# AdaLN block with attention: the low plane's conversion split by key tile over three engines, and x and output transfers in pieces

## The edit

The conversion of `pT_lo` was one VectorE operation over all 13 blocks in the first ten heads, and after that VectorE for tile 0 and ScalarE for tiles 1 to 3. Now GpSimd converts tiles 0 and 1 and VectorE tiles 2 and 3 in the first ten heads; later GpSimd converts tile 0 and ScalarE tiles 1 to 3; the last head stays whole on VectorE. GpSimd does its tiles after scaling the probabilities and ahead of `half_lo`. In heads 1 to 10, padding blocks are no longer converted. The 512 KB load of the next x becomes four 128 KB loads in slots 2 to 5 of a batch, with a semaphore for each tile, and the 512 KB store of the attention output becomes two 256 KB stores in slots 6 and 7 (for the last batch in slots 2 and 3).

```diff
--- before.py
+++ after.py
@@ -87,6 +87,15 @@
+STORE_FROM = 6
+
+
+def stored_through(batches):
+
+    return 16 + 16 * KT * batches
 
 
 def slot_uses(g):
@@ -238,6 +247,7 @@
     mods_steps = sem("mods_steps")
     constants = sem("constants")
     x_loaded = sem("x_loaded")
+    x_tile_loaded = [sem(f"x_tile_loaded{t}") for t in range(TT)]
     stats_steps = sem("stats_steps")
     stats_ready = sem("stats_ready")
     norm_steps = sem("norm_steps")
@@ -257,8 +267,7 @@
     turned_hi_landed = sem("turned_hi_landed")
     turned_lo_landed = sem("turned_lo_landed")
     pT_hi_ready = sem("pT_hi_ready")
-    pT_lo_ready = sem("pT_lo_ready")
-    pT_lo_rest_ready = sem("pT_lo_rest_ready")
+    pT_lo_ready = [sem("pT_lo_gpsimd"), sem("pT_lo_vector"), sem("pT_lo_scalar")]
     out_summed = sem("out_summed")
     gate_picked = sem("gate_picked")
     out_taken = sem("out_taken")
@@ -280,15 +289,22 @@
 
 
 
-    WHOLE_THROUGH = 10
-
-    def shared_through(heads):
-
-        return max(0, min(heads, HEADS - 1) - WHOLE_THROUGH)
-
-    def is_shared(heads):
-
-        return shared_through(heads) > shared_through(heads - 1)
+    LO_FIRST, LO_LATER, LO_LAST = (0, 0, 1, 1), (0, 2, 2, 2), (1, 1, 1, 1)
+
+    def lo_on(heads):
+        return LO_LAST if heads == HEADS else LO_FIRST if heads <= 10 else LO_LATER
+
+    LO_DONE, so_far = {}, [0, 0, 0]
+    for heads in range(1, HEADS + 1):
+        if heads == HEADS:
+            so_far[1] += 1
+        for j, engine in enumerate(lo_on(heads)):
+            if heads < HEADS:
+                so_far[engine] += 1
+            LO_DONE[heads, j] = so_far[engine]
+
+    def lo_tiles(heads, engine):
+        return [j for j in range(TT) if lo_on(heads)[j] == engine]
 
     def at_keys(j):
 
@@ -353,30 +369,41 @@
             sp.wait_ge(half_hi_ready, g * TT + TT)
             turn(0, turned_hi_landed)
             if g > 0:
-                sp.wait_ge(pT_lo_ready, g)
-                if is_shared(g):
-                    sp.wait_ge(pT_lo_rest_ready, (TT - 1) * shared_through(g))
+                for engine in set(lo_on(g)):
+                    sp.wait_ge(pT_lo_ready[engine], LO_DONE[g, lo_tiles(g, engine)[-1]])
             sp.wait_ge(half_lo_ready, g * TT + TT)
             turn(1, turned_lo_landed)
 
         def store_attention(b, src):
-            sp.wait_ge(out_taken, KT * (b + 2))
-            sp.dma_start(attn_T[b].rearrange("(k p) n -> p k n", p=P), src[:, :, :]).then_inc(out_T_free, 16)
-
-        def load_x(b):
+            for k in range(KT):
+                store_half(b, src, k)
+
+        def store_half(b, src, k):
+            sp.wait_ge(out_taken, KT * (b + 1) + k + 1)
+            sp.dma_start(attn_T[b, k * P:(k + 1) * P, :], src[:, k, :]).then_inc(out_T_free, 16)
+
+        def load_x(b, tiles):
 
             sp.wait_ge(hT_ready, KT * b)
-            sp.dma_start(xin[:, :, :], x[b % B].rearrange("(t p) d -> p t d", p=P)).then_inc(x_loaded, 16)
+            for t in tiles:
+                sp.dma_start(xin[:, t, :], x[b % B, t * P:(t + 1) * P, :]).then_inc(x_tile_loaded[t], 16)
 
         for g in range(HEADS):
             b, h = divmod(g, H)
-            if h == BEHIND:
-                if b > 0:
-                    store_attention(b - 1, out_T)
-                load_x(b + 1)
-                if b == LAST:
-                    sp.wait_ge(out_T_free, 16 * B)
-                    sp.dma_start(h_full[:, :, :], attn_T[0].rearrange("(k p) n -> p k n", p=P)).then_inc(attn_loaded, 16)
+
+
+            if b < LAST:
+                if BEHIND <= h < BEHIND + TT:
+                    load_x(b + 1, [h - BEHIND])
+                if b > 0 and STORE_FROM <= h < STORE_FROM + KT:
+                    store_half(b - 1, out_T, h - STORE_FROM)
+            elif h == BEHIND:
+                store_attention(b - 1, out_T)
+                load_x(b + 1, [0, 1])
+            elif h == BEHIND + 1:
+                load_x(b + 1, [2, 3])
+                sp.wait_ge(out_T_free, stored_through(LAST))
+                sp.dma_start(h_full[:, :, :], attn_T[0].rearrange("(k p) n -> p k n", p=P)).then_inc(attn_loaded, 16)
             if GATE_UP_FROM <= g < GATE_UP_FROM + 4:
 
                 n = g - GATE_UP_FROM
@@ -425,6 +452,14 @@
                 pool.tensor_scalar(dst[:, t, :], xin[:, t, :], rstd[:, t:t + 1], shift[:, t:t + 1],
                                    ALU.mult, ALU.add).then_inc(x_normed, 1)
 
+        def pT_lo(heads):
+
+            if heads >= BEHIND:
+                pool.wait_ge(ring_filled, USE["z", heads - BEHIND] + 1)
+            for j in lo_tiles(heads, 0):
+                pool.tensor_scalar(pT[1][:, at_keys(j), :], turned[1][:, at_keys(j), :], 1.0 / PROB_SCALE, 1.0,
+                                   ALU.mult, ALU.mult).then_inc(pT_lo_ready[0], 1)
+
         def slot(g):
             b, h = divmod(g, H)
             for n, i in enumerate(BLOCK_ORDER):
@@ -434,6 +469,7 @@
                 pool.tensor_scalar(blk, blk, row_inv[:, n:n + 1], PROB_SCALE, ALU.mult, ALU.mult).then_inc(probs_ready, 1)
             if g > 0:
                 pool.wait_ge(turned_lo_landed, 16 * g)
+                pT_lo(g)
             for n, i in enumerate(BLOCK_ORDER):
                 pool.wait_ge(half_hi_ready, g * TT + n + 1)
                 cols = slice(HALF_AT[i], HALF_AT[i] + WIDTH[i])
@@ -500,11 +536,11 @@
             act.wait_ge(turned_hi_landed, 16 * heads)
             act.activation(pT[0][:, :, :], turned[0][:, :, :], ACT.Copy,
                            scale=1.0 / PROB_SCALE).then_inc(pT_hi_ready, 1)
-            if is_shared(heads):
-                act.wait_ge(turned_lo_landed, 16 * heads)
-                for j in range(1, TT):
-                    act.activation(pT[1][:, at_keys(j), :], turned[1][:, at_keys(j), :], ACT.Copy,
-                                   scale=1.0 / PROB_SCALE).then_inc(pT_lo_rest_ready, 1)
+            for n, j in enumerate(lo_tiles(heads, 2)):
+                if n == 0:
+                    act.wait_ge(turned_lo_landed, 16 * heads)
+                act.activation(pT[1][:, at_keys(j), :], turned[1][:, at_keys(j), :], ACT.Copy,
+                               scale=1.0 / PROB_SCALE).then_inc(pT_lo_ready[2], 1)
 
         def pick_gates(b):
             act.wait_ge(out_taken, KT * (b + 1))
@@ -512,7 +548,7 @@
 
         def take_out(b, dst):
             act.wait_ge(out_summed, b + 1)
-            act.wait_ge(out_T_free, 16 * b + 16)
+            act.wait_ge(out_T_free, stored_through(b))
             act.wait_ge(gate_picked, b + 1)
             for k in range(KT):
                 act.activation(dst[:, k, :], out_ps[k][:, :], ACT.Copy, scale=gate_now[:, k:k + 1]).then_inc(out_taken, 1)
@@ -602,9 +638,8 @@
                               ALU.subtract).then_inc(weights_lo, 1)
 
         def statistics(count, tiles=range(TT), src=xin):
-            if tiles[0] == 0:
-                dve.wait_ge(x_loaded, 16 * count)
             for t in tiles:
+                dve.wait_ge(x_tile_loaded[t], 16 * (count - 1))
                 dve.bn_stats(bn[:, t, :], src[:, t, :]).then_inc(stats_steps, 1)
 
         def mean_and_variance(count):
@@ -668,7 +703,8 @@
                 op.then_inc(gate_up_lo_ready[0], 1)
 
         def first_residual():
-            dve.wait_ge(x_loaded, 16 * (B + 1))
+            for t in range(TT):
+                dve.wait_ge(x_tile_loaded[t], 16 * B)
             for n in range(KT):
                 use = ("x1", B, n)
                 dve.wait_ge(ring_filled, USE[use] + 1)
@@ -708,9 +744,9 @@
 
         def pT_lo(heads):
             dve.wait_ge(turned_lo_landed, 16 * heads)
-            places = at_keys(0) if is_shared(heads) else slice(0, PLACES)
-            dve.tensor_scalar(pT[1][:, places, :], turned[1][:, places, :], 1.0 / PROB_SCALE, None,
-                              ALU.mult).then_inc(pT_lo_ready, 1)
+            for places in [slice(0, PLACES)] if heads == HEADS else [at_keys(j) for j in lo_tiles(heads, 1)]:
+                dve.tensor_scalar(pT[1][:, places, :], turned[1][:, places, :], 1.0 / PROB_SCALE, None,
+                                  ALU.mult).then_inc(pT_lo_ready[1], 1)
 
         def slot(g):
             b, h = divmod(g, H)
@@ -738,7 +774,7 @@
             dve.reciprocal(row_inv[:, 3:4], row_sum[:, 3:4]).then_inc(inv_ready, 1)
             if h == H - 2:
 
-                dve.wait_ge(out_T_free, 16 * b + 16)
+                dve.wait_ge(out_T_free, stored_through(b))
                 modulate("ln", b + 1, b + 2)
             if ahead:
                 lo(("q", g + 1), [t[:, :] for t in qT], slope_scale(g + 1))
@@ -881,11 +917,10 @@
         def attend(g):
 
             pe.wait_ge(pT_hi_ready, g + 1)
-            pe.wait_ge(pT_lo_ready, g + 1)
             bank = claim(("z", g))
             for j in range(TT):
-                if j > 0 and is_shared(g + 1):
-                    pe.wait_ge(pT_lo_rest_ready, (TT - 1) * shared_through(g) + j)
+                if j == 0 or g + 1 < HEADS:
```

(3 more changed lines are left out.)

## What the kernel has to compute

```python
# x: (8, 512, 256) f32; c: (8, 256); H=16 heads of DH=128; FFN width 1024
mod = (silu(c) @ wmod).reshape(8, 6, 1, -1)
sa, ca, ga, sb, cb, gb = (mod[:, i] for i in range(6))
ga, gb = sign(ga) * max(|ga|, 0.25), sign(gb) * max(|gb|, 0.25)

h = layernorm(x) * (1 + ca) + sa
q, k, v = h @ Wq.T, h @ Wk.T, h @ Wv.T                # 16 heads of 128
scores = clip(q k^T / sqrt(DH), -1024, 1024) + alibi + causal mask
z = softmax(scores) @ v
x = x + ga * (z @ Wo.T)

h = layernorm(x) * (1 + cb) + sb
y = silu(h @ w_gate) * (h @ w_up)
y = keep the two largest magnitudes of every four      # 2:4
out = x + gb * (y @ w_down)
```

## Baseline

| | before |
|---|---|
| median of three runs | 1546.85 us |
| the profiled execution | 1548.2 us, span 1546.3 us |
| TensorE (PE) busy | 1518.0 us, 98% of the span |
| VectorE (DVE) busy | 1242.4 us, 80% |
| ScalarE (ACT) busy | 1236.8 us, 80% |
| GpSimd (POOL) busy | 888.4 us, 57% |
| mean granted TensorE clock | 0.995 of full speed |
| PE waits for `kT_lo` from DVE | 4.2 us, 10 times |
| DVE clamps wait for `half_lo` from POOL, 160 to 1160 us | 8.6 us, 17 times |

### Profiler output for the unedited kernel

The page is one execution under the profiler, slowest core; times in us unless marked ns, Lnnn a source line. Parts: engine busy times, 40 slices in busy tenths (PEclk is TensorE's granted clock), DMA queues, the critical chain, the costliest instruction groups (busy, mean ns, idle before and its releaser), DMA issues.

```text
span 1546.3 us, 26023 instructions
## 1 busy us (share of the span) xinstructions
PE 1518.0 (98%) x8368; PEld 1328.6 (86%) x8368; DVE 1242.4 (80%) x2820; ACT 1236.8 (80%) x2867; POOL 888.4 (57%) x1208
## 2 busy tenths in 40 slices
PE   6999999999999999999999999999999999999997
PEld 6888888888888888888888888888888877888886
DVE  6888878787878787878787878787777877888888
ACT  5877898889888988898888889888988976555553
POOL 2667655665566557555765665566656734444444
PEclk9999999999999999999999999999999999999999
DMA  8455555556554655464546555654656541111100
GB/s 289 86 89 89 86 121 89 90 89 116 95 94 92 118 97 89 89 117 89 90 89 121 95 97 89 122 89 89 110 110 130 103 126 41 42 41 55 41 15 27
DMA packets 458632, 144.83 MB, mean 94 GB/s; under 512 B 435456, under 2 KB 449792, under 8 KB 458496
## 3 DMA queue, kind: packets, MB, share of 16 engines
q1 hardware_dynamic: 458496, 143.18, 47.5%
HBM read 25.70 MB, written 8.39 MB: 22 GB/s over the span
## 4 chain that ended last, share of the span: by engine, by line
PE 83%; DVE 9%; ACT 4%; issue 2%; POOL 2%; DMA 1%; DVEq 0%; SPq 0%; ACTq 0%
PE ring L816 46%; PE ring L891 14%; PE out_ps L905 10%; PE ring L1468 7%; PE out_ps L1492 3%; DVE beats L1289 1%; ACT probs L536 1%; DVE probs L725 1%; POOL kept_lo L1096 1%; DVE pT_lo L712 1%; DVE kT_lo L697 1%; DVE hid L1282 1%; PE ring L1425 1%; ACT x_hat L1129 1%; PE ring L844 1%
## 5 line engine op out<-in xcount | busy, mean ns | idle before, releaser
L434 POOL TENSOR_SCALAR probs<-probs,row_inv 128x512 f32<-128x512 f32 (+3 forms) x512 | 265.0, 540 | 461.6 <-DVE row_inv L734 461.6
L440 POOL TENSOR_TENSOR half_lo<-probs,half_hi 128x512 f16<-128x512 f32 (+3 forms) x512 | 437.4, 887 | 23.9 <-DMA turned_lo<-half_lo 19.1
L536 ACT ACTIVATE probs<-probs,neg_max 128x512 f32<-128x512 f32 (+3 forms) x512 | 284.6, 556 | 147.7 <-DVE neg_max L731 147.4
L731 DVE CUSTOM_DVE_ANT_0 probs<-probs,key_rel 128x512 f32<-128x512 f32 (+3 forms) x512 | 247.6, 502 | 56.6 <-DVE probs L725 2.0
L725 DVE TENSOR_SCALAR probs<-ring 128x512 f32<-128x512 f32 (+1 forms) x384 | 229.1, 597 | 55.5 <-PE ring L816 46.3
L495 ACT CAST half_hi<-probs 128x512 f16<-128x512 f32 (+3 forms) x512 | 207.5, 458 | 3.2 <-DMA turned_hi<-half_hi 2.4
L501 ACT ACTIVATE pT_hi<-turned_hi 128x1664 fp32r<-128x1664 f16 x128 | 204.3, 1596 | 0.0
L1096 POOL TENSOR_TENSOR kept_lo<-hid,kept_hi 128x512 fp32r<-128x512 f32 x62 | 103.1, 1692 | 141.8 <-ACT kept_hi L1160 141.8
L816 PE MATMUL ring<-kT_hi,qT_hi 128*128 128x512 f32 (+3 forms) x512 | 167.3, 327 | 4.2 <-DVE kT_lo L697 4.2
L816 PE MATMUL ring<-kT_lo,qT_hi 128*128 128x512 f32 (+3 forms) x512 | 165.9, 324 | 0.0
L891 PE MATMUL ring<-pT_lo,v_hi 128*128 128x512 f32 (+3 forms) x512 | 165.5, 323 | 0.0
(11 more groups left out here) (168 smaller groups left out, 4159.7 us busy)
## 6 DMA issues: line engine op xcount, KB each, us to landing
xin<-x SPq DMA_DIRECT2D x8, 512.0 KB, 4.9
attn_T<-out_T SPq DMA_DIRECT2D x7, 512.0 KB, 3.9
x<-x SPq DMA_DIRECT2D x7, 512.0 KB, 4.1
attn_in<-attn_T SPq DMA_DIRECT2D x7, 512.0 KB, 5.0
out<-y_out SPq DMA_DIRECT2D x7, 512.0 KB, 2.9
wq_raw<-wqT SPq DMA_DIRECT2D x4, 512.0 KB, 9.7
wk_raw<-wkT SPq DMA_DIRECT2D x4, 512.0 KB, 10.3
wv_raw<-wvT SPq DMA_DIRECT2D x4, 512.0 KB, 10.8
```

What stands on the lines that cost most here:

```text
L434: pool.tensor_scalar(blk, blk, row_inv[:, n:n + 1], PROB_SCALE, ALU.mult, ALU.mult).then_inc(probs_ready, 1)
L440: pool.tensor_tensor(half[1][:, cols], probs[:, AREA[i]:AREA[i] + WIDTH[i]], half[0][:, cols], ALU.subtract).then_inc(half_lo_ready, 1)
L536: act.activation(blk, blk, ACT.Exp, bias=neg_max[:, i:i + 1], scale=-1.0, accum_out=row_sum[:, n:n + 1]).then_inc(exp_done, 1)
L731: dve.tensor_tensor_reduce(blk, blk, key_rel[:, S - WIDTH[i]:S], -SLOPE[h], 3e38, ALU.add, ALU.min, neg_max[:, i:i + 1]).then_inc(max_read ...
```

## Expected

VectorE was taken to bound the early slots and TensorE the later ones. 1546.8 us less 5.9 for the shorter conversions plus 0.4 for clamps waiting on `half_lo` gave 1541.3 us, range 1536.5 to 1546.5.

## On the chip

New time over old: 1.0036, so close to no change.

The changed kernel takes 1551.7 us (median of six runs, 1550.16 to 1552.96) against 1545.95 us for the kernel before (six runs). The ratio is 1.0036, 95% interval 1.0026 to 1.0047: slower by 5.75 us, where 1541.3 us was forecast. The profiled execution of the changed kernel was the fastest of its six (1550.16 us, span 1548.3 us), and that of the kernel before was above its median (1548.2 us, span 1546.3 us), so these two traces show only about 2 us of the difference at the end of the span.

The account below looks back on a forecast made before the run.

Parts of the forecast that it names:

- What bounds the kernel: Early slots: VectorE, almost without a gap, sets the 10.5 us pace; at most about 1.2 us per slot can be regained.
- The price of the two short conversions: VectorE, slots 2 to 10: 0.45 us for both instead of 1.08 us, saving 0.65 us in each of 9, 5.9 us.
- GpSimd's longer queue: Early slots: some 1.0 us more GpSimd work ahead of `half_lo`; 0.4 us in all taken off for clamps that wait.
- What VectorE sheds later buys nothing: Later slots: TensorE is busy for 260 of 260 us, so less VectorE work there gains nothing.
- The forecast's route to a slower kernel: 117 later slots: GpSimd's tile delays `half_lo` by 0.1 us each, 12 us less the early 5, 1554 us; chance of slower 0.06.
- The pieces: Transfers of x and the attention output in pieces: they move nothing that TensorE waits for.

## Looking back

### Why the forecast of a gain was wrong: the divided conversion cost VectorE more, and the later heads were not free

**The main cause.** The kernel got slower by 5.75 us in two places. In the early slots GpSimd's new conversions and its `half_lo` collide with VectorE's two short conversions, and VectorE, which has no slack there, loses 2.5 us. In the later slots and at the handover to the feed-forward, the tile that GpSimd took over comes late or gets in VectorE's way, and 3.3 us are lost. With the early heads alone put back the kernel took 1549.47 us against 1546.2, so everything else costs 3.3 us; with the later heads alone put back it took 1549.11 against 1546.62, so everything else costs 2.5 us; with both put back, and the transfers still in pieces, it took 1546.6 us, the time of before. 3.3 + 2.5 = 5.8 us is the whole of the loss; each part has an interval of about 1.4 us to either side. That these two sets of heads make the loss is shown by the runs; the collision in the early slots is shown by traces and by a run that moves it; how the later slots lose is only in part known.

**What bounds the kernel: right.** VectorE's chain sets the pace of the early slots. Their period went from 10.53 to 10.87 us as the conversion, from its start to the next operation, came to take 1.58 us in two pieces instead of 1.28 us in one, and fell to 10.17 us when VectorE's share became one operation of 0.48 us.

**The price of the two short conversions: this is the step that failed.** The forecast let VectorE's conversion shrink from 1.08 us, its part of the chain, to 0.45 us for 256 + 128 columns: about 0.3 us by the column, and some 0.15 us for a busy GpSimd. So it took 0.65 us off each of nine slots, 5.9 us in all. Instead each slot grew by 0.3 us, 2.7 us from slot 4 to 13. The price by the column was about right where nothing held the operation up: at the shortest 256 columns took 0.28 us, 512 took 0.42 us and all 1664 took 1.00 us, which makes some 0.2 us for 128 (an estimate). What was mis-sized is the time spent beside GpSimd. In the early slots the 256 columns took 0.56 us, and the 128 columns 1.19 us: they started 0.11 us after a GpSimd `half_lo` of 1.21 us and ended 0.09 us after it. When VectorE was given 512 columns in one operation, which then ran among GpSimd's short conversions, and GpSimd 768 columns ahead of `half_lo`, the kernel took 1547.44 us, 4.3 us less than the change, with more columns on VectorE and more work on GpSimd. In one early slot of that kernel the same operation started 0.15 us after `half_lo`, and it took 1.30 us instead of 0.48: the GpSimd operation beside it makes more of the price than the columns or the number of operations. The forecast had named the warning, 512 columns in 1.03 us in a later slot beside GpSimd; the same trace has them in 0.42 us at the shortest. But the stretch of GpSimd's operations beside VectorE was read as a reserve, not as the same line seen from the other side.

The Trainium skill, SBUF — State Buffer, section "Who interferes with whom", says that VectorE and GpSimd share a pair of SBUF ports, that a VectorE operation in a two-port mode contends for it, that one with two SBUF inputs contends with a GpSimd operation that reads SBUF, and that the one that has the pair keeps it for its whole instruction. No run here shows the mode in which the conversions run; by that rule the trace agrees with a two-port one: two ends 0.09 us apart, and VectorE's k and v low planes, which read PSUM and one SBUF tensor, stay at 0.68 to 0.69 us beside any GpSimd work.

**GpSimd's longer queue: right, in the early slots.** It was given 0.4 us of cost by late `half_lo`. In the whole execution the clamps waited 9.6 us for `half_lo` instead of 9.1. In an early slot of the changed kernel VectorE goes from one operation to the next through the clamps, and GpSimd still idles for 3.68 us before its scaling. The queue was never the limit there; the collision was.

**"What VectorE sheds later buys nothing": right; that moving it costs nothing: wrong.** This is the second step that failed, a term that the forecast put at nothing. VectorE was 18 us less busy in 260 us, with TensorE's pace unchanged. But moving tile 0 to GpSimd in the later heads cost 2.6 us (1551.7 us with it, 1549.1 without; 3.3 us when each is compared with the kernel before as timed beside it), in two ways. At the handover to the feed-forward TensorE waited 1.2 us for the tile of the last head but one, which GpSimd took up only after 2.06 us of scaling and which took 1.58 us beside VectorE's low plane of the gate weights, where VectorE used to do it in 0.43 us as the data landed. With this one tile put back the wait was gone and the kernel took 1550.0 us, 1.7 us less; the traces account for 0.9 us of that, and the intervals of the two times overlap. The rest is in the slots between. Of the five kernels traced with GpSimd on the later tiles, three lose 2.3 to 3.1 us against the kernel before from slot 14 to 127, one 0.5 us and one nothing, and the two without it lose nothing. Part of it lies at the batch boundaries: at five of them in these three traces VectorE's low plane of h took 2.1 to 2.5 us, and the slot took 10.45 us. The kernel before has 0.7 us and a slot of 9.3 us at four of these five, and 1.8 us and 10.0 us at the other. That is read from traces and was not isolated by a run, so what makes the later slots lose, and why not in every trace, stays open. The forecast's route to a slower kernel, a tenth of a microsecond in each of 117 slots through `half_lo`, is not what happened: the waits of the clamps for `half_lo` grew by 0.5 us in all.

**The pieces: right.** With them alone the kernel took 1546.6 us against 1546.62.

No run here has both one conversion of 512 columns on VectorE in the early heads and the later heads as before. From 1547.44 us less the 3.3 us of the later heads it would take about 1544 us, an estimate, and 2 us less than the kernel before.

### What to carry to other kernels

Before dividing an operation between VectorE and GpSimd, price each operation that stays on VectorE by the GpSimd operation that can be running when it starts, not by its columns; if a share must stay, place it among short GpSimd operations or where GpSimd idles, and keep it whole, since every further operation can meet a wait of its own. If the two engines already stretch each other, ask which of them now waits: a collision that GpSimd pays from its idle time is cheap, and a smaller VectorE operation that lets GpSimd go first can turn it round. At a handover, a tile given to an engine that works in a fixed order waits for that engine's earlier work, even where the average load has room.

### What was not expected of the hardware

- A conversion of 128 columns on VectorE took 1.18 to 1.19 us in each of eight early slots, more than 512 columns in the kernel that gave VectorE one operation (0.48 us) and nearly as much as 1664 (1.36 us). The same 512 columns took 1.30 us when they started just behind a `half_lo` on GpSimd.
- VectorE was as busy with 384 columns to convert as with 1664 (17.54 against 17.55 us in 20 us). The time that a conversion spends beside a GpSimd operation without ending is recorded as busy, and the profile's list of waits does not show it; the length of an operation beside that of the same operation elsewhere does.
- GpSimd's `half_lo` of 384 columns took 1716 ns beside a whole conversion and 919 ns beside the divided one.
- The later loss differed from trace to trace of nearly the same program (-0.15 to 3.1 us from slot 14 to 127), and the profiled execution of the changed kernel happened to show almost none of it.
